# A cross-attention and FFN kernel: another order of work inside a head group, another engine for v's high parts, and the FFN weight loaded earlier

## Chip, cores and metric

The kernel runs on 8 cores of one Trainium2 chip. Each core computes one of the 8 batch elements, and no core waits for another. The metric is the device time of the slowest core in microseconds.

## What is computed

The reference has four steps, each added to its input. Per batch element, x and the context are 128 x 512, float32:

```python
x = x + L0_xattn(layernorm(x), ctx, mask, bias)  # 32 heads of width 128; w_q, w_k, w_v (4096x512), w_out (512x4096)
x = x + L0_ffn(layernorm(x), weight)             # weight 512x512 rounded to 8 bits by row maximum, as is the input
x = x + L1_xattn(layernorm(x), ctx, ctx)         # 32 heads of width 16, 8 key/value heads
x = x + L1_ffn(layernorm(x))                     # W, bias, and 8 averaged low-rank updates
```

Nearly all weights, 32 MB in float32, belong to the first step, and the change lies in it. There h_q, h_k and h_v are projections by three weights, the scores get a position bias and the mask, a softmax follows, then P times V, then w_out. For the second step the weight's scale is the largest magnitude of a row divided by 127.

## The kernel before

**Groups and pieces.** The 32 heads are taken in 8 groups of 4 (G = 8). A group g has four pieces of weights of 1 MB each: k, v, q and o of g. Every piece is split into a high and a low part of reduced precision (`w_hi`, `w_lo`), and each product is three passes of four matmuls, 128x128 by 512 columns: high by high, high by the activations' low part, low by high. The low part of the weight is thus first read in the last third of a product (`product`, matmul line 562).

**Buffers.** SyncE loads the pieces in the order of the list PIECES (lines 49 to 53) into a ring of N_RAW = 5 raw buffers. `load` waits, ahead of piece i, until piece i - 5 has been split, `sp.wait_ge(*lo_ready(PIECES[i - N_RAW]))` (line 261), and everything later in SyncE's queue waits with it. For the FFN weight `lo_ready` is not a split but `w_rounded`, which VectorE signals at the end of `round_ffn` (line 966). The split parts lie in a second ring of N_SPLIT = 6 pairs, whose slots come free when TensorE has used them. SyncE's queue also holds the position bias of each group (`load_bias`), behind k of the next group and, for the last group, behind o of group G - 3.

**Who splits.** ScalarE copies a piece into its high part (`hi`, line 386), and VectorE subtracts for the low part (`split`, `sub_hi`, line 873). For v from group 3 on, VectorE makes the high part too (line 880), as `hi_on` says, and for v from group 2 on GpSimd makes the low part, 4 instructions of 128x512 (`lo`, line 339), between which it adds the mask to the bias (`add_mask`, line 347). The Trainium engines run their queues in the order written.

**A group on TensorE** (the loop of line 675): project k and q of g+1, transpose K, transpose the probabilities of g, project v of g+1, transpose Q, P times V of g (`attend`, line 621), w_out of g-1 (`output`), scores of g+1 (line 606). For g = 6 the last two follow behind the loop: scores of 7, output of 5, output of 6 with the transpose of the probabilities of 7 inside, attend 7, a broadcast of the FFN scales (line 696), output of 7. Then come the FFN transposes and the rest.

**A group on the other engines.** ScalarE's list (the loop of line 464) has for each g: attn_hi (copy of P times V from PSUM), hi of o, exps, evac_k, hi of k, evac_q, evac_kT, evac_probs, hi of q, evac_v, evac_qT. `evac_*` copies a product out of PSUM, which TensorE needs for its transposes: `transpose_q` waits for `q_out` and `kT_out`. VectorE's list (lines 976 to 1015) has bias_and_max (lines 926 and 929), attn_lo, normalise (lines 933 to 936), the splits, and between them the FFN weight: four maxima (line 948), the scales (line 954), four scalings (line 961, `scale_ffn`), and the rounding (line 966). The scalings stand around normalise of group 7, the rounding behind attn_lo of group 7.

Of the kernel before, what the change touches and what calls it, by code (L numbers as in the profile page):

```python
# [22 lines left out]
P = 128  # L23
# [26 lines left out]
for _g in range(G):  # L50
    PIECES += [(m, _g + 2) for m in "kqv" if _g + 2 < G]
    PIECES += ([("ffn", 0)] if _g == G - 2 else []) + [("o", _g)]
# [5 lines left out]
def hi_on(piece):  # L58

    return "dve" if piece[0] == "v" and piece[1] > 2 else "act"  # L60
# [19 lines left out]
def build_program(nc, x, ctxT, w0, wkv, wq1, wo1, pos_bias, mask, lnw, ffn_w, lora_a, lora_b, lora_w, w1T, bias1,  # L80
                  out):
    with ExitStack() as whole:
# [46 lines left out]
        rseen = sb("rseen", [P, GH], F32)  # L129
# [254 lines left out]
        def _(act):  # L384
# [79 lines left out]
            for g in range(1, G - 1):  # L464
                if g > 1:
                    attn_hi(g - 1)
                    hi(("o", g - 1))
# [4 lines left out]
                if g == 1:  # L472
                    hi(("o", 0))
                elif g < G - 2:
                    hi(("k", g + 2))
                else:
                    hi(("o", G - 2))
                evac_q(g + 1)
                evac_kT(g + 1)
                evac_probs(g)  # L480
                if g == 1:
                    hi(("k", 3))
                hi(("q", g + 2) if g < G - 2 else ("o", G - 1))
                evac_v(g + 1)
                evac_qT(g + 1)
            hi(("wkv", 0))
# [61 lines left out]
        def _(pe):  # L548
# [126 lines left out]
            for g in range(1, G - 1):  # L675
# [3 lines left out]
                transpose_k(g + 1)  # L679
                transpose_probs(g)  # L680
                project("v", g + 1)
                transpose_q(g + 1)
                attend(g)
                if g < G - 2:
                    output(g - 1)
                    scores(g + 1)
            scores(G - 1)
            output(G - 3)
# [174 lines left out]
        def _(dve):  # L863
# [67 lines left out]
            def normalise(g):  # L931
                dve.wait_ge(exp_done, GH * (g + 1))
                link(dve.reciprocal(rsum[:, :], ssum[:, :]))
                link(dve.tensor_scalar(rseen[:, :], rsum[:, :], seen[:, :], None, ALU.mult))
                dve.tensor_tensor(Pr[:, :, :], Pr[:, :, :], rseen[:, :].unsqueeze(2).to_broadcast([P, GH, P]),
                                  ALU.mult).then_inc(normed, 1)
# [7 lines left out]
            def ffn_amax(first, end):  # L944
                dve.wait_ge(*landed(("ffn", 0)))
                for c in range(first, end):
# [3 lines left out]

            def ffn_scales():

# [5 lines left out]
            def scale_ffn(first, end):  # L958
                for c in range(first, end):
# [22 lines left out]
            split(("q", 2))  # L982
            normalise(1)
            attn_lo(0)
# [3 lines left out]
            for g in range(2, G - 1):  # L988
                bias_and_max(g)
                if g == 2:  # L990
                    split(("v", 3))
                attn_lo(g - 1)
                if 2 < g < G - 2:
                    split(("o", g - 1))
# [187 lines left out]
```

## Time before, and how to read the profile

| | us |
|---|---|
| runs of the kernel | 197.8, 199.43, 202.59; median 199.43 |
| profiled execution, its slowest core (core 4), span | 201.9 |
| spans of its 8 cores | 191.0 to 201.9 |
| TensorE busy on core 4 | 184.8 (92%) |
| VectorE, ScalarE, GpSimd busy on core 4 | 146.2, 119.5, 88.5 |
| moved by DMA | 42.64 MB |

The profiled execution is a run of its own, and what is on file of its time is the span, from the first to the last instruction of a core; the three runs are device times. The span lies 1.2% above their median. Times in the rows are microseconds from the start of the core's span. A line such as "L562 PE MATMUL pV<-w_hi,cT_hi" gives the line of the kernel, the engine, the operation, and the tile written with those read. In brackets stands how long the engine was idle before it, and what ended the wait. The granted clock of TensorE is 1.00 at 2.4 GHz and 0.50 at 1.2 GHz; values between them, such as 0.81, stand as the record has them.

### The profile page before, as it was taken

How to read it: one execution, taken by the hardware profiler on the slowest of the kernel's cores; microseconds unless marked ns; L12 is line 12 of the kernel's file. 1: busy time of each engine (PE TensorE's matmuls, PEld its weight loads, DVE VectorE, ACT ScalarE, POOL GpSimd, SP SyncE). 2: the span in 40 equal slices, each digit the busy share in tenths (PEclk: the TensorE clock that was granted, in tenths of full speed). 3: DMA queues.
4: the chain of work that ended last, by engine and by line, in shares of the span. 5: the costliest groups of instructions: out<-in, count | busy, mean ns of one | idle time of the engine just before them, and what ended most of it. 6: DMA issues, size and time to landing. Idle time of an engine off the chain costs nothing.

```text
span 201.9 us, 2499 instructions; the slowest of 8 cores (191.0 to 201.9 us)
## 1 busy us (share of the span) xinstructions
PE 184.8 (92%) x886; PEld 147.1 (73%) x889; DVE 146.2 (72%) x169; ACT 119.5 (59%) x207; POOL 88.5 (44%) x77
## 2 busy tenths in 40 slices
PE   6969999975996999999999999999969999999994
PEld 2345776854884888788888888888758556899863
DVE  1375859799968959767964973986996598866261
ACT  2157798995658557764873874887423515892110
POOL 2700205099539049139009108496881279180010
PEclk9999999999998688888888888888876888888688
DMA  5999999999999899998999799935004700000001
GB/s 148 254 301 350 341 343 337 290 299 322 248 293 311 300 335 314 342 300 250 253 256 331 250 306 297 259 149 188 3 0 162 253 3 0 0 0 5 0 0 52
DMA packets 7932, 42.64 MB, mean 211 GB/s; under 512 B 1136, under 2 KB 1392, under 8 KB 3312
## 3 DMA queue, kind: packets, MB, share of 16 engines
q1 hardware_dynamic: 7920, 42.49, 66.8%
q8 instruction: 7, 0.11, 0.2%
q14 instruction: 5, 0.04, 0.1%
HBM read 42.22 MB, written 0.26 MB: 210 GB/s over the span
## 4 chain that ended last, share of the span: by engine, by line
PE 58%; DVE 16%; DMA 10%; ACT 8%; POOL 5%; issue 2%; SPq 1%; ACTq 0%; DVEq 0%
DMA raw<-in_w 10%; PE pV L562 9%; PE pY L562 8%; PE pK L562 6%; PE pQ L562 6%; DVE w_lo L873 5%; ACT w_hi L386 5%; POOL w_lo L339 5%; PE pS L606 3%; PE pX L803 3%; PE pA L621 3%; DVE raw L961 3%; PE pX L585 2%; PE pY L827 2%; ACT Pr L421 2%
## 5 line engine op out<-in xcount | busy, mean ns | idle before, releaser
L339 POOL TENSOR_TENSOR w_lo<-raw,w_hi 128x512 fp32r<-128x512 f32 (+1 forms) x40 | 56.2, 1432 | 55.1 <-DVE w_hi L880 41.1
L873 DVE TENSOR_TENSOR w_lo<-raw,w_hi 128x2048 fp32r<-128x2048 f32 x26 | 66.9, 2586 | 8.8 <-ACT w_hi L386 8.7
L386 ACT ACTIVATE w_hi<-raw 128x2048 fp32r<-128x2048 f32 (+2 forms) x34 | 59.6, 1753 | 13.7 <-DMA raw<-in_w 13.7
L347 POOL TENSOR_TENSOR pb<-pb,mb 128x512 f32<-128x512 f32 x8 | 16.3, 2036 | 21.6 <-DMA pb<-in_pos_bias 21.6
L421 ACT ACTIVATE Pr<-S,nmax 128x128 f32<-128x128 f32 x32 | 12.4, 391 | 14.2 <-DVE nmax L929 14.2
L926 DVE TENSOR_TENSOR S<-pS,pb 128x512 f32<-128x512 f32 x8 | 5.5, 692 | 17.1 <-PE pS L606 17.1
L562 PE MATMUL pV<-w_lo,cT_hi 128*128 128x512 f32 x32 | 10.0, 439 | 2.6 <-POOL w_lo L339 1.9
L307 POOL TENSOR_TENSOR rs<-ve,mhalf 128x1 f32<-128x1 f32 x4 | 2.2, 558 | 21.9 <-DVE ve L890 21.9
L562 PE MATMUL pK<-w_hi,cT_hi 128*128 128x512 f32 (+1 forms) x36 | 11.0, 430 | 0.0
L562 PE MATMUL pK<-w_lo,cT_hi 128*128 128x512 f32 (+1 forms) x36 | 10.5, 416 | 0.4 <-DVE w_lo L873 0.4
L562 PE MATMUL pV<-w_hi,cT_hi 128*128 128x512 f32 x32 | 10.5, 457 | 0.2 <-ACT w_hi L386 0.2
L562 PEld LDWEIGHTS pV<-w_lo,cT_hi 128*128 128x128 f32 x32 | 6.7, 218 | 5.2 <-POOL w_lo L339 2.3
L562 PE MATMUL pK<-w_hi,cT_lo 128*128 128x512 f32 (+1 forms) x36 | 10.2, 407 | 0.0
L562 PE MATMUL pV<-w_hi,cT_lo 128*128 128x512 f32 x32 | 10.0, 441 | 0.0
L606 PEld LDWEIGHTS pS<-kT,qT 128*128 128x128 f32 x64 | 9.3, 211 | 0.6
L562 PE MATMUL pQ<-w_lo,xT_hi 128*128 128x512 f32 x32 | 9.7, 428 | 0.0
L621 PE MATMUL pA<-PT,V 128*128 128x128 f32 x64 | 9.6, 299 | 0.0
L653 PE MATMUL pA<-identb 128*128 128x512 bf16 x22 | 7.7, 531 | 1.9 <-POOL identb L302 1.9
L562 PE MATMUL pQ<-w_hi,xT_hi 128*128 128x512 f32 x32 | 9.5, 421 | 0.0
L606 PE MATMUL pS<-kT,qT 128*128 128x128 f32 x64 | 9.4, 295 | 0.0
L562 PE MATMUL pQ<-w_hi,xT_lo 128*128 128x512 f32 x32 | 9.2, 413 | 0.0
L621 PEld LDWEIGHTS pA<-PT,V 128*128 128x128 f32 x64 | 9.0, 215 | 0.2
(259 smaller groups left out, 386.4 us busy)
## 6 DMA issues: line engine op xcount, KB each, us to landing
raw<-in_w SPq DMA_DIRECT2D x32, 1024.0 KB, 9.9
pb<-in_pos_bias SPq DMA_DIRECT2D x8, 256.0 KB, 9.7
raw<-in_ffn_w SPq DMA_DIRECT2D x1, 1024.0 KB, 7.8
raw<-in_wq SPq DMA_DIRECT2D x1, 1024.0 KB, 6.7
raw<-in_wo SPq DMA_DIRECT2D x1, 1024.0 KB, 7.4
raw<-in_w1T SPq DMA_DIRECT2D x1, 1024.0 KB, 9.5
raw<-in_wkv SPq DMA_DIRECT2D x1, 768.0 KB, 7.2
y<-in_x SPq DMA_DIRECT2D x1, 256.0 KB, 3.2
```

Source lines behind the costliest of these rows:

```text
L339: ins = pool.tensor_tensor(part(piece, 1)[:, c * n:(c + 1) * n], src[:, c * n:(c + 1) * n], part(piece, 0)[:, c * n:(c + 1) * n].bitcast(F ...
L347: pool.tensor_tensor(bias, bias, mb[:, :].unsqueeze(1).to_broadcast([P, GH, P]), ALU.add)\
L386: act.activation(dst, src, ACT.Copy).then_inc(said, 1)
L421: act.activation(Pr[:, i, :], S[:, i, :], ACT.Exp, bias=nmax[:, i:i + 1], accum_out=ssum[:, i:i + 1]).then_inc(exp_done, 1)
L562: mm = pe.matmul(bank, stat[a][:, c, :], mov[b][:, c, :], start=(first and t == 0 and c == 0), stop=(last and t == 2 and c == DC - 1))
L606: mm = pe.matmul(pS[:, cols], qT[:, cols], kT[:, cols], start=True, stop=True)
L621: mm = pe.matmul(pA[:, cols], V[g % 2][:, cols], PT[:, cols], start=True, stop=True)
L653: pe.matmul(pA[:, :].rearrange("p (i n) -> p i n", i=GH), identb[:, :], identb[:, :].unsqueeze(1).to_broadcast([P, GH, P]), start=True, st ...
L803: mm = pe.matmul(OUT_BANKS[span][:, at:at + HV], PT1[n % 2][:, i * P:(i + 1) * P], v1[:, r * REP + i, :], start=True, stop=True)
L873: dve.tensor_tensor(dst, src, hi.bitcast(F32), ALU.subtract).then_inc(said, 1)
L926: dve.tensor_tensor(S[:, :, :], pS[:, :].rearrange("p (i n) -> p i n", i=GH), pb[g % 2][:, :].rearrange("p (i n) -> p i n", i=GH), ALU.add ...
L961: dve.tensor_scalar(ffn_raw[:, c, :], ffn_raw[:, c, :], winv[:, c:c + 1], ROUND, ALU.mult, ALU.add)\
```

## The change

Seven edits. TensorE projects v before it transposes the probabilities, and runs output of g-1 before attend of g; behind the loop the scores of 7 move inside output of 5, and attend 6 comes behind that. ScalarE makes the high parts of every v, and its order of copies is rewritten: exps, evac_k, hi of o(g-1), evac_q, evac_kT, hi of k(g+2), evac_v, evac_probs, evac_qT, hi of q(g+2), hi of v(g+2). VectorE no longer makes v's high parts, and `split` of a v from group 2 on does nothing now. normalise uses one scalar_tensor_tensor where it used a tensor_scalar and a tensor_tensor. The FFN weight's load moves up in PIECES from ahead of o of group 6 to ahead of o of group 3. Its maxima and scales move to group 4, its scaling and rounding to group 5.

```diff
@@ -49,7 +49,7 @@
 PIECES = [("k", 0), ("v", 0), ("q", 0), ("k", 1), ("q", 1), ("v", 1)]
 for _g in range(G):
     PIECES += [(m, _g + 2) for m in "kqv" if _g + 2 < G]
-    PIECES += ([("ffn", 0)] if _g == G - 2 else []) + [("o", _g)]
+    PIECES += ([("ffn", 0)] if _g == G - 5 else []) + [("o", _g)]
 PIECES += [("wkv", 0), ("wq1", 0), ("wo1", 0), ("w1", 0)]
 L0_PIECES = [p for p in PIECES if p[0] in "qkvo"]
 SPLIT_PIECES = [p for p in PIECES if p[0] != "ffn"]
@@ -57,7 +57,7 @@
 
 def hi_on(piece):
 
-    return "dve" if piece[0] == "v" and piece[1] > 2 else "act"
+    return "act"
 
 
 def lo_on(piece):
@@ -126,7 +126,6 @@
         Pr = sb("Pr", [P, GH, P], F32)
         PT = sb("PT", [P, GC], F32)
         nmax, ssum, rsum = sb("nmax", [P, GH], F32), sb("ssum", [P, GH], F32), sb("rsum", [P, GH], F32)
-        rseen = sb("rseen", [P, GH], F32)
         k1 = pair("k1", [P, 2, P])
         kbd = [pair(f"kbd{r}", [P, KVH // 2, P]) for r in range(2)]
         aT = [pair("aT", [P, GH, P]), kbd[1]]
@@ -464,25 +463,22 @@
             for g in range(1, G - 1):
                 if g > 1:
                     attn_hi(g - 1)
-                    hi(("o", g - 1))
                 exps(g)
                 if g == 1:
                     attn_hi(0)
                 evac_k(g + 1)
-                if g == 1:
-                    hi(("o", 0))
-                elif g < G - 2:
-                    hi(("k", g + 2))
-                else:
-                    hi(("o", G - 2))
+                hi(("o", g - 1))
                 evac_q(g + 1)
                 evac_kT(g + 1)
+                hi(("k", g + 2) if g < G - 2 else ("o", G - 2))
+                evac_v(g + 1)
                 evac_probs(g)
-                if g == 1:
-                    hi(("k", 3))
-                hi(("q", g + 2) if g < G - 2 else ("o", G - 1))
-                evac_v(g + 1)
                 evac_qT(g + 1)
+                if g < G - 2:
+                    hi(("q", g + 2))
+                    hi(("v", g + 2))
+                else:
+                    hi(("o", G - 1))
             hi(("wkv", 0))
             attn_hi(G - 2)
             exps(G - 1)
@@ -677,15 +673,15 @@
                     project("k", g + 1)
                 project("q", g + 1)
                 transpose_k(g + 1)
+                project("v", g + 1)
                 transpose_probs(g)
-                project("v", g + 1)
                 transpose_q(g + 1)
-                attend(g)
                 if g < G - 2:
                     output(g - 1)
+                    attend(g)
                     scores(g + 1)
-            scores(G - 1)
-            output(G - 3)
+            output(G - 3, meanwhile=lambda: scores(G - 1))
+            attend(G - 2)
             output(G - 2, meanwhile=lambda: transpose_probs(G - 1))
             attend(G - 1)
 
@@ -931,9 +927,9 @@
             def normalise(g):
                 dve.wait_ge(exp_done, GH * (g + 1))
                 link(dve.reciprocal(rsum[:, :], ssum[:, :]))
-                link(dve.tensor_scalar(rseen[:, :], rsum[:, :], seen[:, :], None, ALU.mult))
-                dve.tensor_tensor(Pr[:, :, :], Pr[:, :, :], rseen[:, :].unsqueeze(2).to_broadcast([P, GH, P]),
-                                  ALU.mult).then_inc(normed, 1)
+                dve.scalar_tensor_tensor(Pr[:, :, :], Pr[:, :, :], seen[:, :],
+                                         rsum[:, :].unsqueeze(2).to_broadcast([P, GH, P]),
+                                         ALU.mult, ALU.mult).then_inc(normed, 1)
 
             def attn_lo(g):
                 dve.wait_ge(a_hi, g + 1)
@@ -941,22 +937,19 @@
 
             ffn_raw = source(("ffn", 0)).rearrange("p (c n) -> p c n", c=DC)
 
-            def ffn_amax(first, end):
+            def ffn_scales():
                 dve.wait_ge(*landed(("ffn", 0)))
-                for c in range(first, end):
+                for c in range(DC):
                     links[0] += 1
                     dve.tensor_reduce(winv[:, c:c + 1], ffn_raw[:, c, :], AX_X, ALU.max, apply_absolute_value=True)\
                         .then_inc(chain, 1)
-
-            def ffn_scales():
-
                 dve.wait_ge(chain, links[0])
                 dve.tensor_scalar(wscale[:, :], winv[:, :], 1.0 / QMAX, TINY, ALU.mult, ALU.max).then_inc(wscale_done, 1)
                 dve.wait_ge(wscale_done, 1)
                 link(dve.reciprocal(winv[:, :], wscale[:, :]))
 
-            def scale_ffn(first, end):
-                for c in range(first, end):
+            def scale_ffn():
+                for c in range(DC):
                     links[0] += 1
                     dve.tensor_scalar(ffn_raw[:, c, :], ffn_raw[:, c, :], winv[:, c:c + 1], ROUND, ALU.mult, ALU.add)\
                         .then_inc(chain, 1)
@@ -980,39 +973,32 @@
             split(("k", 2))
             bias_and_max(1)
             split(("q", 2))
+            attn_lo(0)
+            split(("v", 2))
             normalise(1)
-            attn_lo(0)
             split(("o", 0))
             split(("k", 3))
             split(("q", 3))
             for g in range(2, G - 1):
                 bias_and_max(g)
-                if g == 2:
-                    split(("v", 3))
                 attn_lo(g - 1)
-                if 2 < g < G - 2:
-                    split(("o", g - 1))
-                if g == G - 2:
-                    ffn_amax(0, 2)
+                if g == G - 3:
+                    scale_ffn()
+                    round_ffn()
+                split(("v", g + 1))
                 normalise(g)
-                if g == 2:
-                    split(("o", 1))
+                if g == G - 4:
+                    ffn_scales()
+                split(("o", g - 1))
                 if g < G - 2:
                     split(("k", g + 2))
                     split(("q", g + 2))
-                    split(("v", g + 2))
-            ffn_amax(2, DC)
-            ffn_scales()
-            split(("o", G - 3))
             split(("o", G - 2))
             bias_and_max(G - 1)
             attn_lo(G - 2)
-            scale_ffn(0, 2)
             normalise(G - 1)
             split(("o", G - 1))
-            scale_ffn(2, DC)
             attn_lo(G - 1)
-            round_ffn()
 
             dve.wait_ge(lora_in, 32)
             dve.wait_ge(loraw_in, 16)
```

## Rows read from the trace of the kernel before

**Rows 1.** Page, core 4: TensorE's granted clock in tenths, 40 equal slices of the span.
```profile
PEclk9999999999998688888888888888876888888688
```

**Rows 2.** Spans and mean granted clock of the cores.
```profile
core 1: 191.0 us, clock 0.982
...
core 4: 201.9 us, clock 0.853
```

**Rows 3.** Windows, core 4: stretch, length, busy per engine, granted clock, DMA, GB/s.
```profile
75.00:137.00 62.00, 61.90 (x290) 53.17 (x290) 46.82 (x44) 42.17 (x71) 31.07 (x23) 0.81 0.90 276
```

**Rows 4.** Timeline, core 4, VectorE: a group's scores are picked up; the next subtraction.
```profile
56.37 0.69 DVE L926 TENSOR_TENSOR S<-pS,pb 128x512 f32<-128x512 f32 x1 [0.85 <-PE pS L606]
...
75.68 0.69 DVE L926 TENSOR_TENSOR S<-pS,pb 128x512 f32<-128x512 f32 x1 [2.29 <-PE pS L606]
...
108.67 0.69 DVE L926 TENSOR_TENSOR S<-pS,pb 128x512 f32<-128x512 f32 x1 [3.11 <-PE pS L606]
...
110.60 3.43 DVE L873 TENSOR_TENSOR w_lo<-raw,w_hi 128x2048 fp32r<-128x2048 f32 x1
...
125.00 0.69 DVE L926 TENSOR_TENSOR S<-pS,pb 128x512 f32<-128x512 f32 x1 [3.11 <-PE pS L606]
```

**Rows 5.** Chain that ended last, core 4: start, us, what.
```profile
40.76 9.32 POOL w_lo L339 x4
...
62.84 1.73 DVE Pr L935
...
111.79 3.15 PE pQ L562 x12
...
115.46 0.53 PE pT L585 x4
...
119.67 1.07 PE pA L621 x8
...
140.19 2.29 DVE raw L961 x2
...
146.84 2.82 DVE raw L961 x2
...
150.32 3.37 PE pY L562 x8
```

**Rows 6.** Groups by shape, core 4: x count, busy, mean ns, idle before.
```profile
L386 ACT ACTIVATE w_hi<-raw 128x2048 fp32r<-128x2048 f32 x29 | 55.3, 1909 | 13.7 <-DMA raw<-in_w 13.7
...
L961 DVE TENSOR_SCALAR raw<-raw,winv 128x512 f32<-128x512 f32 x4 | 5.3, 1358 | 0.0
...
L386 ACT ACTIVATE Qsb<-pQ 128x512 f32<-128x512 f32 x8 | 4.8, 594 | 4.1 <-PE pQ L562 4.1
...
L966 DVE TENSOR_SCALAR ffn<-raw 128x2048 bf16<-128x2048 f32 x1 | 1.7, 1687 | 0.0
```

**Rows 7.** Timeline, core 4, SyncE's DMA issues.
```profile
114.06 0.33 SPq L264 DMA_DIRECT2D raw<-in_ffn_w  x1
...
151.90 0.33 SPq L264 DMA_DIRECT2D raw<-in_wo  x1
152.27 0.43 SPq L264 DMA_DIRECT2D raw<-in_w1T  x1
```

**Rows 8.** Page, DMA issues: size and median us to landing.
```profile
raw<-in_wo SPq DMA_DIRECT2D x1, 1024.0 KB, 7.4
raw<-in_w1T SPq DMA_DIRECT2D x1, 1024.0 KB, 9.5
```

**Rows 9.** Timeline, core 4, GpSimd, one weight's low parts.
```profile
121.97 5.00 POOL L339 TENSOR_TENSOR w_lo<-raw,w_hi 128x512 fp32r<-128x512 f32 x4 [10.09 <-DVE w_hi L880]
```

**Rows 10.** Timeline, core 7, TensorE, after its longest wait in the groups.
```profile
141.23 2.05 PE L562 MATMUL pY<-w_hi,aT_hi 128*128 128x512 f32 x4 [4.40 <-ACT aT_hi L386]
143.08 1.91 PE L562 MATMUL pY<-w_hi,aT_lo 128*128 128x512 f32 x4
```

**Rows 11.** Timeline, core 0, TensorE, a wait that recurs per group.
```profile
112.83 0.66 PE L585 MATMUL pT<-ident,Pr 128*128 128x128 f32 x4 [1.29 <-DVE Pr L935]
```


## The prediction

> **What bounds the kernel now.** First the spans of the cores: core 4 needs 201.9 us at a mean clock of 0.853, core 1 191.0 us at 0.982 [rows 2]. The slowest core is one whose clock fell, so its trace is the one to follow. The slices show when: the full clock holds for twelve slices, some 60 us, and 0.81 follows almost to the end [rows 1]. The windows say what this means for the groups: from 75 to 137 us TensorE is busy for 61.90 of 62 us at 0.81, and DMA is busy at 0.90 with 276 GB/s [rows 3]. There the kernel is bound by TensorE, and no other order of the same products gains anything. One group takes 16.33 us, from 108.67 to 125.00 [rows 4].
>
> The chain of waits then shows where this core's time is not TensorE's: in front, the low parts of v of group 2 on GpSimd, 9.32 us, and a late normalise at 62.84; behind, the FFN scalings, 2.29 and 2.82 us, ahead of the last output at 150.32 [rows 5]. Group 2 to group 3 takes 75.68 - 56.37 = 19.3 us, 3.0 more than a full group [rows 4].
>
> **The new order in one group.** I count t from the end of a group's scores. TensorE takes 3.15 us for a projection or an output, 0.53 for four transposes, 1.07 for P times V or scores [rows 5]. The new order is k 3.15, q 6.30, K transposed 6.8, v 10.0, P transposed 10.5, Q transposed 11.0, output 14.2, attend 15.25, scores 16.33. The sum is the old one.
>
> - P's transpose has 3.15 us more of slack. On cores at the full clock this removes a wait of 1.29 us per group [rows 11]; on core 4 there is none from 75 us on.
> - v's high part on ScalarE: five copies of 1.91 us [rows 6]. Its group then holds four such copies (7.6), six PSUM copies (3.6) and the exponentials (1.6): 12.8 of 16.33 us. Cost 0 beside TensorE's work; the order ends v's copy at t = 15.4, GpSimd's 5.0 us [rows 9] end at 20.4, and v is needed in low parts at 16.33 + 6.8 + 2.1 = 25.2. If the cover went, at most 1.9 us per group would show.
> - normalise with one instruction less: 0 on core 4, as it has 3 us of slack.
>
> **The front: a gain.** v of group 2 is still split on GpSimd until about 50.1, as before [rows 5], so group 1 gains nothing, and P's transpose now stands behind that wait: 0.45 us lost. In group 2 the exponentials no longer stand behind hi of o1, which waited for its landing, and v3's low parts end some 2.5 us earlier. So the 3.0 us over a full group go. Net 2.55 us; bounds 1.5 (a second wait stays) and 5 (a core whose clock is still 1.0 in this group).
>
> **Group 5: a new wait.** With the FFN weight at place 21 of the list, the piece that reuses its raw buffer is place 26, and that is o of group 4. Its load now waits for `w_rounded`, which stands in VectorE's group 5, behind bias_and_max, attn_lo and the four scalings. ScalarE needs o4 in the same group, ahead of evac_q and evac_kT, and TensorE's transpose of Q waits for both of these. Before, wo1 had this wait, and nobody missed it: issued at 151.90 [rows 7].
>
> - VectorE reaches the scalings 1.93 us after picking up the scores (108.67 to 110.60) [rows 4], t = 2.0. Beside GpSimd's subtractions a scaling took 1.36 us, 5.3 for four, the rounding 1.69 [rows 6]: rounded at 9.0 at most. Here GpSimd's four subtractions run from -0.9 to about 4.1, and its next work, the mask of group 6, waits for a bias whose load is queued behind o4. So two of four scalings meet it; the other two I take at half the price, and the rounding at 1.3: 2.0 + 2.7 + 1.4 + 1.3 = 7.4 (low end 6.5).
> - Landing: the nearest case is wo1, issued on idle queues with w1 right behind: 7.4 us, and 9.5 for w1 [rows 7, 8]. o4 lands at 14.9, k7 at about 17.
> - Then hi of o4 1.9, two PSUM copies of 0.5 to 0.6 [rows 6]: 17.8. TensorE wanted to start at 10.5. Cost **+7.3 us** (5.6 to 9.0). Queued behind SyncE's wait are k7, the bias, q7, v7 and o5, behind ScalarE's all its later copies.
> - Do these come late as well? At 3.1 us per MB behind k7: q7 21, v7 24, o5 27, the wkv piece 37, wq1 40. TensorE needs them at 24.5 + 3.15 and later, each has 1 to 3 us of slack; cost 0, with 3.6 us if a load takes 3.5 us.
> - Clock: on core 7, eight matmuls after a wait of 4.40 us took 143.08 + 1.91 - 141.23 = 3.76 us, against two thirds of 3.15 = 2.1 [rows 10, 5]. A wait of 7 us invites the same: **+1.5 us** (0 to 3.3).
>
> The Trainium skill, page "TensorE: Matmul & The Clock Gate", section "Part 1: The HAM clock gate (the 'warmup' mystery)", says that an idle array goes back to 1.2 GHz. The rows of core 7 agree, 2.05 us for four matmuls where 1.05 is usual on core 4. By a reading in which idleness cost nothing but itself, the sum below would be 1.5 us less.
>
> The Trainium skill, page "SBUF — State Buffer", section "Who interferes with whom", says that VectorE and GpSimd take a shared pair of ports in turns, each for a whole instruction. By that rule the scalings wait only while GpSimd has work; by the measured price taken flat, rounding ends at 9.0 and the sum is 1.6 us more.
>
> **The tail: a gain.** From 125.00 to the end of the last output at 153.69 [rows 4, 5] core 4 needed 28.7 us. Its TensorE work is 16.33 + 3.15 + 0.53 + 1.07 + 1.07 + 3.15 = 25.3, so 3.4 are waits or a low clock. The scalings leave VectorE there, so normalise 7 and the last attn_lo come earlier. What is late next is the copy of attend 6, behind hi of wkv, and normalise 7 again: 1.0 together. Net **-2.4 us** (-3.3 to -1).
>
> **Sum.** 7.3 + 1.5 - 2.55 - 2.4 = +3.85 on 201.9: 205.75. The median of the runs is 199.43 / 201.9 = 0.988 of the profiled span, so 203.2 us. All low ends give -2.7, all high ends +9.8: 197 to 209.
>
> **Rivals.**
> 1. *The streams behind o4 come late.* If a load takes 3.5 us instead of 3.1, nine in a row are 3.6 us late, TensorE waits again in group 6 or 7. For it: all eight cores start their queues after the same wait; core 7 waited 4.40 us in that place. Against: 1 to 3 us of slack. 205.75 + 3.6 = 209.35, or 206.8 us. 0.2.
> 2. *Break-even.* The place is group 2 and group 5 together: the front gives 5 us, as on a core whose clock falls only after group 2, and rounding and landing take their low ends. +5.6 + 1.5 - 5 - 2.4 = -0.3: 199.1 us. It decides when group 2 to group 3 takes under 14.5 us on the slowest core. For it: the clock may fall late; against: core 4 is at 0.81 from 60 us. 0.22.
> 3. *Not slower: the clock comes back.* The wait in group 5 is the first long idle stretch of a slowed core. If its clock afterwards is 1.0, then, as cores 4 and 1 differ by 10.9 us over some 140 us, the 76 us left give back 5.9: 199.9, or 197.4 us. Decides if all slowed cores show it. Against: after the low slices the clock came back to 0.8 only [rows 1]. With a large front it is faster than 195.4. 0.1.
> 4. *The change doesn't do what it says*: ScalarE, with 12.8 us a group, holds back TensorE on every core, some 0.5 us for five groups beyond the forecast: 205.7 us. 0.03.
>
> **Numbers.** The forecast has 0.45, and its own range is 197 to 209. I keep that as the range; it takes in all rivals' middles. A measurement of this kernel tells about 2% from no change: under 195.4 is faster, over 203.4 slower. Faster: part of rival 3 and a full gain without the wait, 0.13. Slower: rivals 1 and 4, and something under half of the forecast, 0.42. Within 2%: 0.45.
>
> **What the changed profile would show.** Right: SyncE issues o4 straight after the rounding, with k7, q7, v7 and o5 within some 3 us; ScalarE idle before a `w_hi` until DMA, some 10 us; TensorE idle some 7 us ahead of `pX<-ident,Qsb` in group 5; a clock of 0.5 behind it; no scaling in the chain near the end; group 2 to 3 in about 16.3 us; the last output 26 to 27 us after the scores of group 6. Wrong: o4 landed before ScalarE asks for it, group 5 under 18 us, or a wait of TensorE for v's low parts in every group.

## The result: 206.7 us, slower by more than the prediction said

The changed kernel takes 206.66 us in the median (205.78 to 208.42), the kernel before, beside it, 200.57 us. The ratio is 1.045, with an interval of 1.034 to 1.057. The forecast was 203.2 us within 197 to 209: slower, but by 1.9% and not by 4.5%.

In some executions, whatever the kernel, one or more pairs of cores hold a granted clock of 0.81 from about 60 us on, and the profile of before was such a one. The experiments are therefore also compared core by core, among "full cores", those with a mean clock of 0.9 or more over the span. Their median span is 192.3 to 194.3 us for the kernel before, on the four chips of the experiments, and 201.8 us for the changed one (32 cores): 7.5 to 9.5 us between them. As the kernel before differs by 2 us from chip to chip, a difference between two variants on two chips is known no better than that; where it matters, each is also set against the kernel before on its own chip.

The page of the changed kernel, core 6, has the clock, the chain by engine and by line, and two lines of DMA issues with their time to landing:

```profile
PEclk9987999999579999999999955999955999999999
...
PE 40%; DMA 27%; DVE 15%; ACT 6%; POOL 4%; issue 4%; SPq 1%; DVEq 0%; ACTq 0%
DMA raw<-in_w 14%; DMA raw<-in_wkv 9%; PE pY L558 7%; PE pK L558 6%; DMA row_b<-in_lnw 5%; PE pV L558 5%; DVE w_lo L869 5%; POOL w_lo L338 4%; ACT w_hi L385 4%; PE pQ L558 3%; PE pX L799 2%; DVE raw L954 2%; PE pX L581 1%; PE pY L823 1%; PE
...
raw<-in_w SPq DMA_DIRECT2D x32, 1024.0 KB, 11.6
...
raw<-in_wkv SPq DMA_DIRECT2D x1, 768.0 KB, 17.7
```

The clock [rows 1] is no longer at 0.8: it is full, with three dips to 0.5, in the slices from 51, 117 and 148 us on. DMA now has 27% of the chain, where it had 10%. The loads of weights take 11.6 us to land (9.9 before), and wkv, the key and value weight of the third step, 17.7 (7.2 before). The spans of the cores show the same everywhere:

```profile
core 0: 197.7 us, clock 0.940
...
core 6: 203.7 us, clock 0.925
...
die 0 (median of its cores): 200.3 us, clock 0.940
die 1 (median of its cores): 201.7 us, clock 0.932
```

To compare at the same clock I use core 0 of the kernel before, at 0.98. First the timeline of VectorE on that core, where scores are picked up (L926), then the same of the changed kernel's core 6, with the rounding among them:

```profile
39.75 0.69 DVE L926 TENSOR_TENSOR S<-pS,pb 128x512 f32<-128x512 f32 x1 [1.33 <-PE pS L606]
...
57.03 0.69 DVE L926 TENSOR_TENSOR S<-pS,pb 128x512 f32<-128x512 f32 x1 [0.86 <-PE pS L606]
...
105.63 0.69 DVE L926 TENSOR_TENSOR S<-pS,pb 128x512 f32<-128x512 f32 x1 [1.91 <-PE pS L606]
...
133.65 0.69 DVE L926 TENSOR_TENSOR S<-pS,pb 128x512 f32<-128x512 f32 x1 [0.69 <-PE pS L606]
```

```profile
41.07 0.69 DVE L922 TENSOR_TENSOR S<-pS,pb 128x512 f32<-128x512 f32 x1 [1.12 <-PE pS L602]
...
61.65 0.69 DVE L922 TENSOR_TENSOR S<-pS,pb 128x512 f32<-128x512 f32 x1 [1.01 <-PE pS L602]
...
104.23 0.68 DVE L922 TENSOR_TENSOR S<-pS,pb 128x512 f32<-128x512 f32 x1
...
110.32 1.23 DVE L959 TENSOR_SCALAR ffn<-raw 128x2048 bf16<-128x2048 f32 x1
...
143.42 0.68 DVE L922 TENSOR_TENSOR S<-pS,pb 128x512 f32<-128x512 f32 x1
```

| from scores to scores | before, core 0 | after, core 6 | difference | forecast |
|---|---|---|---|---|
| 1 to 2 | 17.3 | 20.6 | +3.3 | +0.45 |
| 2 to 5 | 48.6 | 42.6 | -6.0 | -3.0 |
| 5 to 7 | 28.0 | 39.2 | +11.2 | +8.8 and part of the tail |
| 7 to the end | 60.4 | 60.3 | -0.1 | the tail, -2.4 |

The end is the span of the core, 194.0 and 203.7 us. The start adds 1.3 us. The sum is +9.7.

The waits behind these numbers stand on TensorE, in brackets the idle time and what ended it. First group 1 of the kernel before, core 0, then core 6 of the changed kernel:

```profile
46.35 0.66 PE L585 MATMUL pT<-ident,Pr 128*128 128x128 f32 x4 [1.30 <-DVE Pr L935]
...
50.78 1.20 PE L562 MATMUL pV<-w_lo,cT_hi 128*128 128x512 f32 x4 [1.94 <-POOL w_lo L339]
```

```profile
52.09 2.08 PE L558 MATMUL pV<-w_lo,cT_hi 128*128 128x512 f32 x4 [3.89 <-POOL w_lo L338]
...
102.92 1.06 PE L602 MATMUL pS<-kT,qT 128*128 128x128 f32 x8
...
121.22 1.08 PE L581 MATMUL pX<-ident,Qsb 128*128 128x128 f32 x4 [8.09 <-ACT kT L385]
121.96 2.05 PE L558 MATMUL pY<-w_hi,aT_hi 128*128 128x512 f32 x4
...
127.82 1.06 PE L602 MATMUL pS<-kT,qT 128*128 128x128 f32 x8
...
151.68 2.05 PE L558 MATMUL pY<-w_hi,aT_hi 128*128 128x512 f32 x4 [6.98 <-ACT aT_hi L385]
```

The wait of 8.09 us is the forecast one, ahead of the transpose of Q in group 5, and behind it four matmuls take 2.05 us, at half clock. The other two, 3.89 us in group 1 and 6.98 us ahead of output 6, were not in the sum; in group 1 the two waits of before, 1.30 and 1.94 us, have become one, with half clock behind it. On the eight cores the three waits are 3.6 to 5.9 us, 6.4 to 8.5 us and 4.7 to 9.0 us.

The table counts from one pickup by VectorE to the next, and in group 5 that is more than TensorE lost. TensorE starts the scores of 5 at 102.92 and those of 6 at 127.82, 24.9 us, against 15.7 before: +9.2. VectorE picks them up at 131.78 only, as it is inside a split whose piece had landed late:

```profile
129.57 2.29 DVE L869 TENSOR_TENSOR w_lo<-raw,w_hi 128x2048 fp32r<-128x2048 f32 x1 [2.02 <-ACT w_hi L385]
131.78 0.68 DVE L922 TENSOR_TENSOR S<-pS,pb 128x512 f32<-128x512 f32 x1
```

From there to the scores of 7 TensorE needs 14.0 us instead of 12.3, another 1.8.

ScalarE's timeline names what both later waits hang on, and SyncE's shows the first load of the held queue:

```profile
118.20 1.91 ACT L385 ACTIVATE w_hi<-raw 128x2048 fp32r<-128x2048 f32 x1 [10.39 <-DMA raw<-in_w]
...
149.57 1.48 ACT L385 ACTIVATE w_hi<-raw 128x1536 fp32r<-128x1536 f32 x1 [6.38 <-DMA raw<-in_wkv]
```

```profile
111.57 0.80 SPq L263 DMA_DIRECT2D raw<-in_w  x2
```

The rounding ends at 111.5, o4 is issued at 111.57 and ScalarE takes it up at 118.20: 6.6 us. One thread goes through four engines: VectorE rounds, SyncE issues, ScalarE copies o4 and only then evacuates Q and the transposed K, and TensorE transposes Q at 121.22.

### The profile page after: what moved, and what is told of

It is laid out like the page before. It is cut to its first block, busy times and chain, and to the rows that moved or that the text cites. A ratio compares the mean times of both kernels' runs of the same rounds, so it can differ in the third digit from the quotient of the medians.

```text
span 203.7 us, 2491 instructions; the slowest of 8 cores (197.7 to 203.7 us)
## 1 busy us (share of the span) xinstructions
PE 172.0 (84%) x886; PEld 136.8 (67%) x889; DVE 136.0 (67%) x156; ACT 127.1 (62%) x212; POOL 90.9 (45%) x77
## 4 chain that ended last, share of the span: by engine, by line
PE 40%; DMA 27%; DVE 15%; ACT 6%; POOL 4%; issue 4%; SPq 1%; DVEq 0%; ACTq 0%
DMA raw<-in_w 14%; DMA raw<-in_wkv 9%; PE pY L558 7%; PE pK L558 6%; DMA row_b<-in_lnw 5%; PE pV L558 5%; DVE w_lo L869 5%; POOL w_lo L338 4%; ACT w_hi L385 4%; PE pQ L558 3%; PE pX L799 2%; DVE raw L954 2%; PE pX L581 1%; PE pY L823 1%; PE pA L617 1%
## 5 line engine op out<-in xcount | busy, mean ns | idle before, releaser
L385 ACT ACTIVATE w_hi<-raw 128x2048 fp32r<-128x2048 f32 (+2 forms) x39 | 69.0, 1778 | 29.4 <-DMA raw<-in_w 22.8
L869 DVE TENSOR_TENSOR w_lo<-raw,w_hi 128x2048 fp32r<-128x2048 f32 x26 | 64.9, 2508 | 27.9 <-ACT w_hi L385 27.8
L338 POOL TENSOR_TENSOR w_lo<-raw,w_hi 128x512 fp32r<-128x512 f32 (+1 forms) x40 | 58.7, 1497 | 49.5 <-ACT w_hi L385 49.5
L346 POOL TENSOR_TENSOR pb<-pb,mb 128x512 f32<-128x512 f32 x8 | 18.2, 2271 | 38.9 <-DMA pb<-in_pos_bias 38.9
L558 PE MATMUL pY<-w_hi,aT_hi 128*128 128x512 f32 x16 | 7.3, 601 | 7.0 <-ACT aT_hi L385 7.0
L581 PE MATMUL pX<-ident,Qsb 128*128 128x128 f32 x32 | 5.7, 310 | 8.1 <-ACT kT L385 8.1
L930 DVE SCALAR_TENSOR_TENSOR Pr<-Pr,seen,rsum 128x512 f32<-128x512 f32 x8 | 10.2, 1280 | 0.3
L581 PEld LDWEIGHTS pX<-ident,Qsb 128*128 128x128 f32 x32 | 4.5, 161 | 8.6 <-ACT Qsb L385 8.3
L558 PEld LDWEIGHTS pY<-w_hi,aT_hi 128*128 128x128 f32 x16 | 4.3, 294 | 7.8 <-ACT w_hi L385 7.1
L558 PE MATMUL pV<-w_hi,cT_lo 128*128 128x512 f32 x32 | 8.6, 391 | 0.0
## 6 DMA issues: line engine op xcount, KB each, us to landing
raw<-in_w SPq DMA_DIRECT2D x32, 1024.0 KB, 11.6
raw<-in_wkv SPq DMA_DIRECT2D x1, 768.0 KB, 17.7
```

Of the source, the lines that this page charges most:

```text
L338: ins = pool.tensor_tensor(part(piece, 1)[:, c * n:(c + 1) * n], src[:, c * n:(c + 1) * n], part(piece, 0)[:, c * n:(c + 1) * n].bitcast(F ...
L346: pool.tensor_tensor(bias, bias, mb[:, :].unsqueeze(1).to_broadcast([P, GH, P]), ALU.add)\
L385: act.activation(dst, src, ACT.Copy).then_inc(said, 1)
L558: mm = pe.matmul(bank, stat[a][:, c, :], mov[b][:, c, :], start=(first and t == 0 and c == 0), stop=(last and t == 2 and c == DC - 1))
L581: mm = pe.transpose(bank[:, i * P:(i + 1) * P], src(i), ident[:, :])
L869: dve.tensor_tensor(dst, src, hi.bitcast(F32), ALU.subtract).then_inc(said, 1)
```

## Experiments

"Own buffer" means that the FFN weight lands in 8 KB a partition of its own, later used by the low-rank weights and the scale row.

### The FFN weight alone, put back and brought in

e1: the changed kernel, FFN steps as before.

```diff
-    PIECES += ([("ffn", 0)] if _g == G - 5 else []) + [("o", _g)]
+    PIECES += ([("ffn", 0)] if _g == G - 2 else []) + [("o", _g)]
...
-                if g == G - 3:
-                    scale_ffn()
-                    round_ffn()
```

> The changed kernel with only the FFN weight taken back: its load, maxima, scales, scaling and rounding stand where they stood before the change; the new orders on TensorE and ScalarE and v's high parts on ScalarE stay. Theory A (the load of o4 waits for the rounding in group 5, and what follows from that wait: half clock and a late wkv piece): the 8.1 us wait ahead of Q's transpose and the 7.0 us wait ahead of output 6 both go, group 5 takes 14 to 16.5 us, and the time is 186 to 194 us, faster than the kernel before. Rival B (the new orders themselves cost, ScalarE having too much per group, or the merged wait in group 1): over 200 us, and at least 2% slower than the kernel before.

e2: the changed kernel with the own buffer.

```diff
-                sp.wait_ge(*lo_ready(PIECES[i - N_RAW]))
+                sp.wait_ge(*lo_ready(SPLIT_PIECES[i - N_RAW]))
...
+        own = sb("own", [P, WC], F32)
+        lora_down, lora_up, wsb = [own[:, n * D:(n + 1) * D] for n in range(3)]
```

> The changed kernel with all its orders, only the FFN weight lands in a buffer of its own (8 KB a partition, shared later with the low-rank weights and the scale row), so that no other load waits for its rounding; the four scalings and the rounding stay in group 5 on VectorE. Theory A: both long waits go, 184 to 192 us. Rival C (the work itself in group 5, 5.3 us of VectorE ahead of normalise, is the cost, not the buffer): group 5 keeps at least 3 us of extra wait ahead of P's transpose and the time stays over 196 us.

e3: the kernel before, with only the FFN weight early.

```diff
+    PIECES += ([("ffn", 0)] if _g == G - 5 else []) + [("o", _g)]
...
+                if g == G - 3:
+                    scale_ffn()
+                    round_ffn()
                 if 2 < g < G - 2:
                     split(("o", g - 1))
```

> The kernel before with only the FFN weight's load moved up to group 3, maxima and scales in group 4, scaling and rounding in group 5. Theory A: the same wait appears in the old order; ScalarE's copy of o4 stands ahead of the exponentials there, so TensorE waits earlier and longer than 8 us, and the time is 210 to 222 us. Rival B: within 2% of the kernel before.

The times on one chip, where the kernel before took 197.92 us: e1 206.57, e2 205.0, e3 210.67 (ratio 1.072, 1.053 to 1.091). By the times alone theory A is refuted in e1 and e2. The spans of e1 tell why:

```profile
core 1: 185.8 us, clock 0.972
...
core 5: 202.8 us, clock 0.839
```

Core 5 is at 0.839, core 1 at 0.972, with 17 us between them. On that chip 30 of 40 cores of e1, and 28 of 40 of e2, were at the low clock, against 6 of 56 of the kernel before. Among full cores e1 has a median of 191.5 us and e2 186.4, against 201.8 for the changed kernel: 10 and 15 us less. On these full cores the wait ahead of Q's transpose is gone in both. The one ahead of output 6 falls to 1.9 to 2.8 us in e1 and 2.2 to 3.1 us in e2, about what three cores of the kernel before have there (2.0 to 4.4 us). Rival C fails too: the wait ahead of P's transpose in group 5 of e2 is 0.8 to 1.2 us, not 3. VectorE's extra work does cost something: group 5 takes 15.8 us in e2 where it takes 14.1 in e1.

e3 needs no such care, as only 4 of its 32 cores were low. In the old order the early FFN weight makes the wait by itself, ScalarE first, then TensorE:

```profile
117.11 1.91 ACT L386 ACTIVATE w_hi<-raw 128x2048 fp32r<-128x2048 f32 x1 [15.45 <-DMA raw<-in_w]
```

```profile
121.09 1.11 PE L585 MATMUL pX<-ident,Ksb 128*128 128x128 f32 x4 [10.87 <-ACT Ksb L386]
```

Its full cores take 203.8 us, 11 more than the kernel before on that chip (192.8). The edit of e3 moves the buffer and VectorE's work together, but ScalarE waits for DMA here. So the load behind the rounding makes this wait in either order.

### The changed kernel again

e5 is the changed kernel, unaltered, on another chip.

> The changed kernel itself, once more, beside the others on one chip. In the first set, cores of the variants with the new order stayed at a granted clock of 0.81 from about 58 us on, far more of them (28 to 40 of 40 to 48 cores) than of the kernel before (6 of 56), while the changed kernel on its own chip showed none. Theory E (the new order brings the lower clock on): over half of its cores are low here, and the time is 212 to 217 us. Theory F (the variants differ from it by something they share, such as a missing wait): few low cores, 205 to 208 us.

Measured: 207.96 us (ratio 1.028, 1.015 to 1.041), and 6 of 40 cores low, 18 of 56 of the kernel before. Full cores: 201.4 us. Theory E falls. On this chip and two later ones together, 40 of 264 core spans of the kernel before were low (15%), and 54 of 496 of the variants of the new order (11%). What brought the low clock to three variants on the first chip is not settled.

### The wait in group 1

e6 puts P's transpose ahead of v in group 1 only; e7 does so with the own buffer.

```diff
+                if g == 1:
+                    transpose_probs(g)
                 project("v", g + 1)
-                transpose_probs(g)
+                if g > 1:
+                    transpose_probs(g)
```

> The changed kernel with one thing put back: in group 1 alone TensorE transposes P ahead of v's projection, as before the change. Theory G (one long gap instead of two short ones in group 1 costs a stretch at half clock): the 4 to 6 us wait ahead of v's low parts becomes about 1.3 plus 2 us, the granted clock stays 1.00 through 46 to 56 us, scores of 2 end 1.5 to 3.5 us earlier, and the time falls by that much at an equal clock. If the half-clock stretch also brings on the clock of 0.81 at 58 us, then far fewer cores are low than in e5. Rival: under 0.5 us of difference, and as many low cores.

> The buffer of its own for the FFN weight, and P's transpose ahead of v in group 1. Theory A with G: on cores at full clock 181 to 187 us. If the lower clock comes from the half-clock stretch, most cores are full and the time is 186 to 193 us, faster than the kernel before; if it comes from dense work in general, most cores are low and the time is 198 to 205 us.

e6: 206.39 us, full cores 200.2, 1.2 less than e5. TensorE still waits for GpSimd, on seven of the eight cores:

```profile
52.12 2.07 PE L558 MATMUL pV<-w_lo,cT_hi 128*128 128x512 f32 x4 [5.18 <-POOL w_lo L338]
```

The transpose took 0.7 us out of the wait (5.9 us on the cores of the changed kernel with the same GpSimd time), and the half clock stayed. So e6 did not make the short waits that theory G asks for, and does not decide it. Only core 3 has them, 1.91 us ahead of v's low parts: its scores 1 and 2 are picked up 18.8 us apart, against 20.8 to 21.7 us on the others, and four matmuls still take 2.03 us. e7: 196.32 us, full cores 185.8, next to e2's 186.4.

e8 (own buffer) and e9 (ring as in the change) have VectorE split v of group 2.

```diff
-    return "pool" if piece[0] in ("wkv", "wq1", "wo1", "w1") or (piece[0] == "v" and piece[1] > 1) else "dve"
+    return "pool" if piece[0] in ("wkv", "wq1", "wo1", "w1") or (piece[0] == "v" and piece[1] > 2) else "dve"
```

> The buffer of its own for the FFN weight, and v of group 2 split by VectorE instead of GpSimd. The wait ahead of v's low parts in group 1 falls from 4 to 6 us to under 3 us, scores of 2 end 2 to 4 us earlier than in e2 at an equal clock: on full cores 181 to 187 us. With the clock as in e7: 186 to 193 us, or 198 to 205 us.

> The changed kernel with one thing altered: v of group 2 is split by VectorE instead of GpSimd. In the trace of the changed kernel GpSimd's four subtractions for this v take 9.0 us, as three of them stand behind VectorE's, and TensorE waits 3.9 to 5.9 us and then runs at half clock. If that stretch costs what scores of 1 to scores of 2 show (20.6 to 21.7 us, against 17.2 before), the time falls by 3.5 to 6 us against the changed kernel, to 201 to 204 us on cores at full clock, and the wait of group 5 stays at 8 us. Rival: the wait of group 5 swallows it, since the loads set the pace; then under 1.5 us.

e9: 198.44 us beside 198.71 for the kernel before (1.010, 1.006 to 1.014). Full cores 193.6 against 201.4 to 201.8: 8 us, where 3.5 to 6 were expected. Set against the kernel before on its chip it is 1.3 us slower, and e5 is 7.1, so the place is worth 6 to 8 us. The prediction, with group 1 at +0.45, had none of it. VectorE's pickups of scores 1 and 2 are 15.0 us apart instead of 20.6:

```profile
38.56 0.69 DVE L923 TENSOR_TENSOR S<-pS,pb 128x512 f32<-128x512 f32 x1 [1.13 <-PE pS L603]
...
53.60 0.68 DVE L923 TENSOR_TENSOR S<-pS,pb 128x512 f32<-128x512 f32 x1
```

The wait of group 5 stays, and so does the one behind it, so the rival (the loads swallow the gain) falls:

```profile
112.30 1.09 PE L582 MATMUL pX<-ident,Qsb 128*128 128x128 f32 x4 [6.90 <-ACT kT L386]
...
142.55 2.05 PE L559 MATMUL pY<-w_hi,aT_hi 128*128 128x512 f32 x4 [7.88 <-ACT aT_hi L386]
```

e8: 187.53 us, ratio to the kernel before 0.927 (0.909 to 0.944); full cores 182.8. The forecast was met.

Why does GpSimd end late enough for a wait of 3.6 to 5.9 us? Its rows are, for core 0 of the kernel before and cores 6 and 1 of the changed kernel:

```profile
41.41 9.32 POOL L339 TENSOR_TENSOR w_lo<-raw,w_hi 128x512 fp32r<-128x512 f32 x4 [8.70 <-ACT w_hi L386]
```

```profile
42.97 9.07 POOL L338 TENSOR_TENSOR w_lo<-raw,w_hi 128x512 fp32r<-128x512 f32 x4 [5.93 <-ACT w_hi L385]
```

```profile
42.62 11.37 POOL L338 TENSOR_TENSOR w_lo<-raw,w_hi 128x512 fp32r<-128x512 f32 x4 [8.69 <-ACT w_hi L385]
```

Four instructions that take 5.0 us elsewhere [rows 9] took 9.3 to 9.4 us on every core of the kernel before, and 8.5 to 9.1 us on cores 0, 2, 6 and 7 of the changed one. Core 6 is no later than before: counted from the pickup of scores 1, its GpSimd ends after 10.97 us, and core 0 of before after 10.98. What it lost is the merged wait (3.89 us instead of 1.30 and 1.94) and, for the rest of the 3.3 us, the half clock behind it.

On cores 1, 3, 4 and 5 GpSimd took 11.3 to 11.4 us and ended 2 us later. Taken singly, two of the four last 2.9 and 3.3 us on core 6, and three of them 3.1 to 3.3 us on core 1, each through one of VectorE's subtractions of 2.3 to 3.3 us; a free one takes 1.25. So the new order lets a third instruction meet a subtraction on half of the cores. Core 6, of which e9's expectation says it, is not one of them.

The Trainium skill, page "SBUF — State Buffer", section "Who interferes with whom", has the rule that VectorE and GpSimd share a pair of ports, which one of them holds for a whole instruction while the other is blocked. The trace agrees, with its 3.3 us against 1.25.

### The second wait

e4, and e11 the same kernel on another chip, move ScalarE's copy of wkv.

```diff
-            hi(("wkv", 0))
             attn_hi(G - 2)
             exps(G - 1)
+            hi(("wkv", 0))
```

> The changed kernel with ScalarE's copy of the wkv piece moved behind the copy of P times V of group 6 and the exponentials of group 7. Theory A with the second wait as one of ScalarE's queue: the 7.0 us ahead of output 6 shrink to under 2 us, part of it comes back as a wait for P of 7 behind wq1 or for wkv, and the time is 199 to 203 us. Rival D (the second wait is of the loads themselves, all of whose later users come late by the same amount): 205 us or more.

> The changed kernel with ScalarE's copy of the wkv piece moved behind the exponentials of group 7, as in e4, once more, since nearly all cores of e4 were at the low clock. If the low clock goes with the chip and the hour and not with the code, most cores are full here. At full clock the second wait, 5.6 to 8.4 us in the changed kernel, was ScalarE's queue if full cores take 195 to 199 us, and that of the loads if they take 200 us or more.

e4: 215.57 us, with 40 of 48 cores low, so its time tells nothing of the copy; its 8 full cores take 201.0. e11: 206.61 us (1.047, 1.040 to 1.055), full cores 199.4. The wait ahead of output 6 falls to 0.78 us, and one of 2.7 to 7.9 us comes ahead of attend 7, where ScalarE's copy of P stands behind those of wkv and wq1:

```profile
145.36 1.17 PE L558 MATMUL pY<-w_hi,aT_hi 128*128 128x512 f32 x4 [0.78 <-ACT aT_hi L385]
...
154.13 2.07 PE L617 MATMUL pA<-PT,V 128*128 128x128 f32 x8 [4.75 <-ACT PT L385]
```

At 199.4 us e11 lies between the two bounds, under 199 for ScalarE's queue and from 200 on for the loads. Against the kernel before on its own chip it is 7.1 us slower, as e5 is on its own, so the order of copies gained nothing. e15 moves 0.77 MB of loads from ahead of wkv to behind wq1.

```diff
-                if piece == ("o", G - 1):
+                if piece == ("wq1", 0):
                     sp.dma_start(lora_down[:, :], lora_a).then_inc(lora_in, 16)
```

> The changed kernel with the loads of the low-rank weights and the last bias row, 0.77 MB, moved from ahead of wkv to behind wq1. If the second wait is queueing behind everything that group 5 held back, it falls by their transfer time, 2.3 us at 340 GB/s, from 5.6 to 8.4 us to 3 to 6 us, and the time by 2 to 3 us against the changed kernel, 201.5 us on full cores: 198 to 200. If it is set by when SyncE may issue wkv, no difference.

e15: 200.52 us (1.007, 1.000 to 1.013), full cores 195.0, 6.5 less than the changed kernel, or 4.9 if each is set against the kernel before on its chip. The forecast was 2 to 3. The wait ahead of output 6 is 0.8 to 1.4 us, that of group 5 is untouched, and wkv lands in 11.4 us instead of 17.7:

```profile
121.83 1.09 PE L581 MATMUL pX<-ident,Qsb 128*128 128x128 f32 x4 [8.47 <-ACT kT L385]
...
145.59 1.17 PE L558 MATMUL pY<-w_hi,aT_hi 128*128 128x512 f32 x4 [0.78 <-ACT aT_hi L385]
```

```profile
raw<-in_wkv SPq DMA_DIRECT2D x1, 768.0 KB, 11.4
```

SyncE issues wkv at 131.39, against 131.89 on the changed kernel's core 6, so the 6.3 us are not in the issue. They lie in the transfers. These are the windows of core 6 from 132 us on, until wkv has landed, for the changed kernel and e15 (columns: stretch, length, TensorE, weight loads, VectorE, ScalarE, GpSimd, clock, DMA share, GB/s):

```profile
132.00:150.00 18.00, 11.51 (x63) 9.14 (x61) 11.28 (x9) 11.36 (x20) 12.26 (x9) 0.92 0.97 294
```

```profile
132.00:143.00 11.00, 9.89 (x53) 7.85 (x52) 8.52 (x6) 11.00 (x20) 10.33 (x6) 1.00 1.01 352
```

With the small loads in it the stream moved 294 GB/s, without them 352.

### The place of the rounding, and the best version

e14: as e9, with scaling and rounding right behind the scales, in group 4.

> As e9 (v of group 2 split by VectorE, the ring of buffers as in the change), with the scaling and rounding in group 4 instead of 5. The load of o4 can start some 9 to 11 us earlier. If the wait of group 5 is set by the rounding's place, it falls from 7 to 8 us to under 2 us, VectorE's splits of group 4 come 5 us late and give 1 to 3 us back, and full cores take 184 to 189 us against 193.6. If not, 192 us or more.

e14: 190.83 us, full cores 181.8, 11.8 less than e9 and better than the 184 to 189 expected. The wait of group 5 is gone. A new one of 1.9 to 2.7 us for a late split stands in group 4, as expected, and the second wait is 1.1 to 6.9 us. Core 1 has:

```profile
96.91 1.89 PE L559 MATMUL pY<-w_lo,kbd_hi 128*128 128x512 f32 x4 [2.10 <-DVE w_lo L870]
...
133.31 1.17 PE L559 MATMUL pY<-w_hi,aT_hi 128*128 128x512 f32 x4 [3.58 <-ACT aT_hi L386]
```

So with the same ring of buffers the place of the rounding decides over the wait of group 5.

e10: own buffer, v of group 2 on VectorE, rounding in group 6, the copy of wkv late. e13: the same with the low-rank weights loaded behind wq1. e12: e8 with v's high parts on VectorE.

```diff
+                if g == G - 2:
+                    scale_ffn()
+                    round_ffn()
```

> The FFN weight in a buffer of its own, v of group 2 split by VectorE, and two more steps: the scaling and rounding go to group 6, and ScalarE's copy of the wkv piece behind the exponentials of group 7. Against e8: the wait of 2.2 us ahead of P's transpose in group 5 and its half clock go, as does most of the 1.5 to 5 us ahead of output 6. On full cores 177 to 182 us against 182.8, and the time 181 to 186 us where the clock is full on all cores. If the loads set the pace, 182 us on full cores, as in e8.

> As e10, with the loads of the low-rank weights, which share the FFN weight's buffer and so wait for the rounding, moved behind the load of wq1. In e10 the wkv load stood behind them, was issued at 126.3 and made ScalarE and TensorE wait 6.8 and 9.2 us. If that was all, full cores take 176 to 182 us (189.4 in e10, 182.8 in e8) and the time is 180 to 186 us at full clock. If dense work only brings the low clock on, over half the cores are low and the time is over 195 us.

> As e8, but the high parts of v from group 3 on are made by VectorE again, as before the change. The prediction priced ScalarE's five copies at nothing; then this one is no faster than e8. VectorE has 1.2 us more per group and GpSimd starts its low parts later or earlier by 2 us: 182 to 186 us on full cores. Rival: ScalarE's queue is what holds the groups, and this one is 2 us or more faster.

e10: 192.73 us (0.983, 0.979 to 0.986), full cores 189.4, slower than e8 and than the 177 to 182 expected. Sharing the own buffer made the low-rank loads wait for the rounding, and wkv stood behind them, the mistake of the change once more:

```profile
136.53 1.48 ACT L390 ACTIVATE w_hi<-raw 128x1536 fp32r<-128x1536 f32 x1 [6.81 <-DMA raw<-in_wkv]
```

e13: full cores 180.9, the lowest of all; 189.96 us, ratio 0.926 (0.911 to 0.941), as e8's. e12: 191.5 us, full cores 183.2 against 182.8 in e8, on another chip. Against the kernel before on their own chips e12 is 9.1 us faster and e8 11.5, and groups 2 and 3 take 14.8 us each in e12 and 13.6 to 14.3 in e8. So making v's high parts on ScalarE costs nothing, as priced, and may be worth some 2 us.

## Why the prediction was wrong in size

- **The wait in group 5**: the mechanism was right at each station, the rounding, the load behind it, ScalarE's queue, the transpose of Q. The wait was 8.09 us, forecast 7.3 (6.4 to 8.5 on the eight cores). On TensorE the group lost 9.2 us, forecast 8.8, and that this is so near is in part luck: 8.1 of wait and some 2.7 of half clock, forecast 1.5, against 1.6 that the new order gains in a group at full clock (15.7 to 14.1). e3, e14 and e2 show the cause.
- **"v of group 2 is still split on GpSimd until about 50.1, as before [rows 5], so group 1 gains nothing, and P's transpose now stands behind that wait: 0.45 us lost"** is the first step that failed. The 0.45 us stands for the transposes, and the wait did grow by 0.65. What was left out, at a price of nothing, is the clock: two waits with work between them become one of 3.89 us, with half clock behind it, and core 6 lost 3.3 us. And 50.1 was an end read under one interleaving of two engines. It held on half of the cores, once counted from the scores; on the others GpSimd ended 2 us later, TensorE waited 5.9 us, and the scores of 1 and 2 are picked up 21.6 to 22.2 us apart, 17.3 on most cores of before. e9 gains 6 to 8 us here, since it also removes what the kernel before lost there.
- **"Do these come late as well? [...] cost 0"** is the second. Rival 1, with 0.2, was the right one there: the second wait is 4.7 to 9.0 us, VectorE's late pickup and 1.8 us of group 6 stand ahead of it, and e15 removes the wait with 4.9 to 6.5 us. The 3.1 us per MB behind it is 338 GB/s, where rows 3 have 276, in a stretch bound by TensorE. From 132 us on the stream of core 6 moved 294 GB/s, which is 3.6 us per MB, as rival 1 has it. Its price of 3.6 us was still too low, as the four loads ahead of wkv, in plain sight in SyncE's queue, were left out.
- **The gains**: groups 2 to 4, from the scores of 2 to those of 5, gained 6.0 us at full clock, forecast -3.0, for a core at 0.81. On core 0 of before three waits stood there, 1.91 us for v's low parts and 2.14 and 1.29 us for P's transpose [rows 11 have the last kind]. The tail's -2.4 was eaten by the second wait.
- **Clock**: the forecast took a core at 0.81 as the one to follow. All 32 cores of the changed kernel were full, so waits counted undiluted, and the slowest core of before was in part one at 0.81. Rival 2's sign appeared, 14.3 us from the scores of 2 to those of 3, with the clock full; its 199.1 us did not, as it had neither loss of the two steps above. Rival 3, a slowed core that comes back at full clock after the wait of group 5, cannot be read from the changed kernel, whose cores were not slowed. e4 has such cores, with the same wait. Its page and the row of core 1 say that they come back at 0.81:

```profile
PEclk9999999998598888888888856888865888888887
```

```profile
126.41 1.09 PE L581 MATMUL pX<-ident,Qsb 128*128 128x128 f32 x4 [5.71 <-ACT kT L385]
```

The slices are at 8 ahead of this wait, at 5 and 6 from 122 to 133 us, and at 8 again behind it. So rival 3 falls. Rival 4 fell: from 61 to 104 us TensorE is busy all the time (columns: stretch, length, TensorE, weight loads, VectorE, ScalarE, GpSimd, clock, DMA share, GB/s):

```profile
61.00:104.00 43.00, 43.00 (x235) 36.69 (x234) 33.07 (x30) 37.29 (x58) 22.60 (x15) 1.00 0.90 297
104.00:131.00 27.00, 18.91 (x86) 15.55 (x86) 14.38 (x14) 11.22 (x20) 6.80 (x5) 0.81 0.63 181
```

The Trainium skill, page "TensorE: Matmul & The Clock Gate", section "Part 1: The HAM clock gate (the 'warmup' mystery)", says that an idle array falls to 1.2 GHz. The trace agrees at all three long waits, the three dips to 0.5 in the profile.

## What to carry to other kernels

When a load moves in a ring of buffers, look up which later load now waits for its last reader, and what stands behind that load in the issuing queue and behind its consumer in the next. Follow the stalled queue to its end with every transfer in it, small ones too. A duration of an engine that shares something with another holds for the interleaving in which it was read; when the order on either changes, bound it from both sides. When two waits become one, price the clock behind the long one too: 3.3 us here, where 0.45 was priced.

## What was not expected of the hardware

- Four small loads ahead of wkv, 0.77 MB, cost 6.3 us of its landing on core 6 (17.7 to 11.4 us; 16.3 to 20.8 and 11.2 to 13.2 us on the eight cores). At the 294 GB/s of that stretch they would be 2.7 us. Which of the four it is was not tried.
- One wait of 3.6 to 5.9 us in group 1 led to half clock on all eight cores, four matmuls in 2.07 us. Waits of 1.3 and 1.9 us with work between them, as before the change, left the four at 1.2 us on six of eight cores.
- The same four subtractions of GpSimd took 5.0, 9.1 or 11.4 us, as none, two or three of them met a subtraction of VectorE.
- The granted clock of 0.81 came in pairs of cores, on 40 of 264 core spans of the kernel before on three chips, and on 30 of 40, 28 of 40 and 40 of 48 of three variants (e1, e2, e4) on one chip. The changed kernel had 0 of 32 on one chip and 6 of 40 on another. The two cores of a pair (0 and 1, 2 and 3, and so on) fell together: in the profile of e1, 2 and 3 are at 0.843 and 0.852, beside 0 and 1 at 0.955 and 0.972. No experiment settled what sets it. The Trainium skill, page "TensorE: Matmul & The Clock Gate", section "Seeing it yourself", has a limiter that takes a whole die to 13/16 of the clock, once three of its cores run dense matmuls. The trace agrees in the level, 0.81, and disagrees in the rest: all eight cores run the same matmuls here, yet most spans are at the full clock, and in e1 half a die was low.
